# A mixture-of-experts layer without a combine stage: expert units read and add the output rows themselves

**Profile.** One profiled execution on the slowest core, in us unless ns is written; L12 is line 12 of the kernel. 1 busy time (PEld: TensorE's weight loads), 2 busy tenths in 40 slices (PEclk: granted clock), 3 DMA queues, 4 the chain that ended last, 5 costly groups with the idle time before them and its releaser, 6 DMA issues. The chain is left out here.

```text
span 3453.9 us, 64873 instructions
## 1 busy us (share of the span) xinstructions
PE 3081.6 (89%) x23334; PEld 2092.7 (61%) x23334; DVE 2698.2 (78%) x4607; ACT 2321.0 (67%) x5151; POOL 795.1 (23%) x856
## 2 busy tenths in 40 slices
PE   6875999999999999999998558999999999999980
PEld 4443344334434433344343248999999999999980
DVE  5436888898888888988885688888888887888856
ACT  2330777777778777777877457777777777777750
POOL 0001011111111111111111004444444444444420
PEclk9995999999999999999999758999999999999995
DMA  7772122121112221111120414665555555655539
GB/s 256 213 226 63 49 63 63 52 58 47 46 49 63 63 63 50 60 44 47 52 62 14 171 61 174 212 212 211 214 203 204 206 206 211 213 212 212 204 107 388
DMA packets 116997, 459.74 MB, mean 133 GB/s; under 512 B 22608, under 2 KB 24656, under 8 KB 83920
## 3 DMA queue, kind: packets, MB, share of 16 engines
q0 software_dynamic: 43872, 257.46, 21.0%
q1 hardware_dynamic: 69936, 188.81, 16.7%
q10 hardware_dynamic: 2880, 9.44, 0.7%
HBM read 343.68 MB, written 110.89 MB: 132 GB/s over the span
## 5 line engine op out<-in xcount | busy, mean ns | idle before, releaser
L608 ACT ACTIVATE probs<-scores 128x512 f32<-128x512 f32 (+3 forms) x2560 | 1227.1, 532 | 420.3 <-PE scores L753 370.8
L624 DVE TENSOR_REDUCE maxima<-fill 128x2 f32<-128x1024 f32 x768 | 908.9, 1221 | 110.7 <-PE fill L706 104.8
L1316 DVE TENSOR_TENSOR w_lo<-X,w_hi 128x512 fp32r<-128x512 f32 x852 | 575.8, 691 | 187.8 <-ACT w_hi L1265 156.2
L753 PE MATMUL scores<-Q,K 50*128 50x512 f32 (+3 forms) x2560 | 597.1, 463 | 73.2 <-ACT probs L608 51.8
L1375 PE MATMUL gu<-x_hi,w_hi 128*128 128x256 f32 x2272 | 644.5, 284 | 1.4 <-DVE x_lo L1321 1.4
L1375 PE MATMUL gu<-x_lo,w_hi 128*128 128x256 f32 x2272 | 644.4, 284 | 0.0
L1375 PE MATMUL gu<-x_hi,w_lo 128*128 128x256 f32 x2272 | 644.3, 284 | 0.0
L753 PEld LDWEIGHTS scores<-Q,K 50*128 50x128 f32 x2560 | 243.1, 186 | 644.0 <-ACT probs L608 610.5
L1265 ACT CAST w_hi<-X 128x512 fp32r<-128x512 f32 x852 | 514.1, 621 | 148.2 <-DMA X<-wi_up_in,wrow 130.6
L769 PE MATMUL acc<-probs,V 128*32 128x512 f32 (+3 forms) x5120 | 602.8, 550 | 0.9 <-POOL probs L569 0.9
L1375 PEld LDWEIGHTS gu<-x_hi,w_hi 128*128 128x128 f32 x2272 | 437.5, 193 | 1.8 <-DVE x_lo L1321 1.8
(11 more groups left out here) (199 smaller groups left out, 3830.2 us busy)
## 6 DMA issues: line engine op xcount, KB each, us to landing
qparts<-parts SPq DMA_DIRECT2D x128, 128.0 KB, 2.2
kparts<-parts SPq DMA_DIRECT2D x128, 128.0 KB, 2.3
vstore<-vst SPq DMA_DIRECT2D x16, 1024.0 KB, 4.5
Q<-qparts SPq DMA_DIRECT2D x128, 128.0 KB
K<-kparts SPq DMA_DIRECT2D x128, 128.0 KB
V<-vstore SPq DMA_DIRECT2D x16, 1024.0 KB, 16.6
yrows<-zeros SPq DMA_DIRECT2D x16, 1024.0 KB, 4.2
y_again<-yrows SPq DMA_DIRECT2D x16, 1024.0 KB, 26.9
```

Of the source, the lines that this page charges most:

```text
L608: nc.scalar.activation(probs[:, s % NP, h, c0:CH], scores[:, bank(s * QH + h, par, SB, NS * QH), c0:CH], ACT.Exp, scale=SCALE).then_inc(pr ...
L624: last = nc.vector.tensor_reduce(maxima[:, g, :, hp, t4, part], both, AXX, ALU.max)
L753: last = mm(scores[:, bank(n + a, par, SB, NS * QH), c0:CH], K[r0:r0 + KROWS, par, kt // 4, hp, kt % 4 * P:(kt % 4 + 1) * P], Q[r0:r0 + KR ...
L1316: nc.vector.tensor_tensor(w_lo[:, n % 2, i, c0:c0 + SLICE], raw[:, n % 2, i, c0:c0 + SLICE], w_hi[:, n % 2, i, c0:c0 + SLICE].bitcast(F32) ...
```

**Timings so far.**

| what | value |
|---|---|
| time, median of 3 runs | 3455.11 us (3453.28 to 3469.87) |
| the profiled execution: time, span | 3455.64 us, 3453.9 us |
| busy share of the span | PE 89%, DVE 78%, ACT 67%, POOL 23% |
| granted TensorE clock, mean | 0.942 |
| PE busy, 3280 to 3330 us | 50.00 of 50 us, clock 1.00 |
| no PE work, 3380 to 3454 us | DMA share 0.95, 392 GB/s |
| mean of one gather: rows; wi_gate; wi_up; wo | 1178; 1100; 1126; 1122 ns |
| 1980 to 2080 us (route) | PE busy 58.47 of 100 us, clock 0.59 |

**Task.**

```python
# x = x + attention(layernorm(x)); then, on xn = layernorm(x), N = 8192 rows, D = 256, F = 1024, E = 8:
probs = softmax(xn @ gate_w.T); top_p, top_e = top_k(probs, 2); top_p /= sum(top_p)
out = 0
for k in range(2):
    pos = position of each row among the rows that chose expert top_e[:, k]
    valid = pos < 1280
    disp[e, pos] = xn                       # rows of each expert, valid ones only
    y = (silu(disp @ wi_gate[e].T) * (disp @ wi_up[e].T)) @ wo[e].T
    out += where(valid, top_p[:, k] * y[top_e, pos], 0)
return x + out
```

**Change tried.** The combine stage and its table of result rows go, and with them the stores of zeros to the table during attend. Route stores the residual rows to the output itself, and stores the slot weights of all rows to a small DRAM table. For each unit GpSimd waits until the scatter of the unit before has landed, then gathers 2 x 128 weights of 4 bytes and 2 x 128 output rows of 1 KB; these four gathers stand between the gather of rows and the gathers of weights. The result copy moves from ScalarE to VectorE, where one instruction multiplies by the weight and adds the old row, and the scatter goes to the output. Slots without a row are left out by a bounds check. The four index tables are padded to 640 bytes, and the rows are numbered in the order of the output.

```diff
-                sp.dma_start(yrows[0:B * S * 2]... , zeros[:]...).then_inc(y_zeroed, 16)
...
-                    sp.dma_start(x1rows[b], X[:, b]).then_inc(x1_out, 16)
+                    sp.dma_start(out[b], X[:, b]).then_inc(x1_out, 16)
...
+                sp.wait_ge(weighed, 1)
+                sp.dma_start(wflat.rearrange("(b p j k) o -> p b (j k o)", b=B, p=P, j=J),
+                             by_row.rearrange("p (b j) k -> p b (j k)", b=B)).then_inc(weights_out, 16)
...
+                def gather_old(n):
+                    if n >= 2:
+                        pool.wait_ge(y_put, (n - 1) * UT).then_inc(passed, 1)
+                    if n >= 1:
+                        pool.wait_ge(y_out[(n - 1) % 2], 16 * UT * ((n + 1) // 2)).then_inc(passed, 1)
+                    for t in range(UT):
+                        at = n * UT + t
+                        nc.gpsimd.indirect_dma_start(
+                            out=w_slot[:, n % 2, t, 0:1], out_offset=None, in_=wflat,
+                            in_offset=bass.IndirectOffsetOnAxis(ap=wsel[:, at:at + 1].bitcast(U32), axis=0),
+                            bounds_check=2 * B * S - 1, oob_is_err=False).then_inc(old_in[n % 2], 16)
+                        nc.gpsimd.indirect_dma_start(
+                            out=old[:, n % 2, t], out_offset=None, in_=outrows,
+                            in_offset=bass.IndirectOffsetOnAxis(ap=dest[:, at:at + 1].bitcast(U32), axis=0),
+                            bounds_check=B * S - 1, oob_is_err=False).then_inc(old_in[n % 2], 16)
...
                 for n in range(UNITS):
                     if n:
                         scatter(n - 1)
                     if n + 2 < UNITS:
                         gather_x(n + 2)
+                    gather_old(n)
+                    if n + 2 < UNITS:
                         gather_w(n + 2)
...
-                    put(n, 0)          # ScalarE: nc.scalar.copy(ysb[:, n % 2, t], yp[:, t, 0:D])
...
-                    put(n, 1)
...
+                def put(n, t):         # VectorE
+                    dve.wait_ge(y_ready, n * UT + t + 1)
+                    if t == 0:
+                        dve.wait_ge(old_in[n % 2], (n // 2 + 1) * 32 * UT)
+                        at_least(dve, y_out[n % 2], (n // 2) * 16 * UT)
+                    nc.vector.scalar_tensor_tensor(out=ysb[:, n % 2, t], in0=yp[:, t, 0:D], scalar=w_slot[:, n % 2, t, 0:1],
+                                                   in1=old[:, n % 2, t], op0=ALU.mult, op1=ALU.add).then_inc(y_put, 1)
...
-                    for v, j in after:
+                    for v, j in after[:len(after) // 2]:
                         split_lo(v, j)
+                    put(n, 0)
+                    for v, j in after[len(after) // 2:]:
+                        split_lo(v, j)
+                    put(n, 1)
...
-def build_combine(nc, c, x1rows, yrows, out):
```

More of the change, by code:

```diff
@@ L48 @@
 TILES = UNITS * UT
+PADDED = -(-TILES // 32) * 32
+OUTSIDE = 1 << 16
 SLOTS = UNITS * UNIT
@@ L412, in _, with build_attend @@
                 over_batches(pe, body)
-def build_attend(nc, c, qparts, kparts, vstore, yrows):
+def build_attend(nc, c, qparts, kparts, vstore):
     X, wsum, ident = c["X"], c["wsum"], c["ident"]
@@ L437, in build_attend @@
         addend = sb("addend", [P, NC, 4, QH, J], F32)
-        ZC = C64 * 2 * D // (4 * NQ)
-        zeros = sb("zeros", [P, ZC], F32)
-        zeros_made, y_zeroed = sem("zeros_made"), sem("y_zeroed")
         scores = ps("scores", [P, SB, CH], F32)
@@ L513, in body @@
                     rows(par, NC - 1, number(q, use_of(kind, "M", NC - 1)) + 1)
-                    sp.dma_start(yrows[0:B * S * 2].rearrange("(p g r) d -> g p (r d)", p=P, g=4 * NQ)[ds(q * 4, 4)]
-                                 .rearrange("g p x -> p g x"), zeros[:].unsqueeze(1).to_broadcast([P, 4, ZC])).then_inc(y_zeroed, 16)
                     if kind != "last":
@@ L524, in _ @@
                     rows(0, g, PROLOGUE.index(("M", g, None)) + 1)
-                sp.wait_ge(zeros_made, 1)
                 each_quad(body)
-                sp.wait_ge(y_zeroed, 16 * NQ)
             @block.gpsimd
@@ L560, in _ @@
                 pool.wait_ge(maxima_set, 1)
-                nc.gpsimd.memset(zeros[:], 0.0).then_inc(zeros_made, 1)
-                pool.wait_ge(zeros_made, 1)
                 def mask(q, s):
@@ L804, in first_floats, with build_route @@
     return X.rearrange("p b j d -> p (b j d)")[:, 0:n]
-def build_route(nc, c, gate_w, wi_gate, wi_up, wo, xrows, x1rows):
+def build_route(nc, c, gate_w, wi_gate, wi_up, wo, xrows, wflat, out):
     X, ident = c["X"], c["ident"]
-    rowof, dest, wrow, W = c["rowof"], c["dest"], c["wrow"], c["W"]
+    rowof, dest, wsel, wrow, W = c["rowof"], c["dest"], c["wsel"], c["wrow"], c["W"]
     with ExitStack() as ctx:
@@ L829, in build_route @@
         row_code = sb("row_code", [P, C64], F32)
-        spare = sb("spare", [P, TILES], F32)
+        by_row = sb("by_row", [P, C64, 2], F32)
         unit_no = sb("unit_no", [P, UNITS], F32)
@@ L871, in build_route @@
         raw = first_floats(X, PIECES * KD * F).rearrange("p (i f) -> p i f", i=PIECES)
-        x1_out, w0_in = sem("x1_out"), sem("w0_in")
+        x1_out, w0_in, weighed, weights_out = sem("x1_out"), sem("w0_in"), sem("weighed"), sem("weights_out")
         gw_loaded, consts, stat_done, mv_done, std_done, rstd_done, xn_done = (sem("r_" + n) for n in
@@ L886, in _ @@
                 for b in range(B):
-                    sp.dma_start(x1rows[b], X[:, b]).then_inc(x1_out, 16)
+                    sp.dma_start(out[b], X[:, b]).then_inc(x1_out, 16)
                 for b in range(B):
                     sp.wait_ge(xn_done, b * J + J)
-                    sp.dma_start(xrows.rearrange("(p b j) d -> p b j d", b=B, j=J)[:, b],
+                    sp.dma_start(xrows.rearrange("(b p j) d -> p b j d", b=B, j=J)[:, b],
                                  xn[:, b]).then_inc(rows_out, 16)
@@ L894, in _ @@
                     sp.dma_start(raw[:, i], src[0].rearrange("p k f -> p (k f)")).then_inc(w0_in, 16)
+                sp.wait_ge(weighed, 1)
+                sp.dma_start(wflat.rearrange("(b p j k) o -> p b (j k o)", b=B, p=P, j=J),
+                             by_row.rearrange("p (b j) k -> p b (j k)", b=B)).then_inc(weights_out, 16)
                 sp.wait_ge(rows_out, 16 * B)
                 sp.wait_ge(w0_in, 16 * PIECES)
+                sp.wait_ge(weights_out, 16)
             @block.gpsimd
@@ L908, in _ @@
                                allow_small_or_imprecise_dtypes=True).then_inc(consts, 1)
-                nc.gpsimd.iota(row_no[:], pattern=[[1, C64]], base=-HALF, channel_multiplier=C64,
-                               allow_small_or_imprecise_dtypes=True).then_inc(consts, 1)
-                nc.gpsimd.iota(spare[:], pattern=[[P, TILES]], base=2 * B * S, channel_multiplier=1,
+                nc.gpsimd.iota(row_no[:], pattern=[[S, B], [1, J]], base=-HALF, channel_multiplier=J,
                                allow_small_or_imprecise_dtypes=True).then_inc(consts, 1)
@@ L918, in _ @@
                                allow_small_or_imprecise_dtypes=True).then_inc(consts, 1)
-                pool.wait_ge(consts, 11)
+                pool.wait_ge(consts, 10)
                 nc.gpsimd.affine_select(out=before[:], in_=before[:], compare_op=ALU.is_ge, fill=1.0, base=0,
@@ L924, in _ @@
             def _(act):
-                act.wait_ge(consts, 12)
+                act.wait_ge(consts, 11)
                 def deviation(b):
@@ L962, in _ @@
                 pe.wait_ge(gw_loaded, 16)
-                pe.wait_ge(consts, 12)
+                pe.wait_ge(consts, 11)
                 def body(b, more):
@@ L1047, in _ @@
                 dve.wait_ge(logits_done, B)
-                dve.wait_ge(consts, 12)
+                dve.wait_ge(consts, 11)
                 lg = logits.rearrange("p b i j e -> p (b i j) e")
@@ L1105, in _ @@
                 then(v.tensor_scalar(owner[:], owner[:], float(P), part_no[:, 0:1], ALU.mult, ALU.add))
-                then(v.tensor_copy(wrow[:], owner[:]))
+                then(v.tensor_copy(wrow[:, 0:UNITS], owner[:]))
                 other = count[:, 0]
@@ L1116, in _ @@
                 then(v.tensor_scalar(valid[:], place[:], float(CAP) + 0.5, None, ALU.is_lt))
-                then(v.tensor_tensor(W[:], W[:], valid[:], ALU.mult))
+                v.tensor_tensor(by_row.rearrange("p c k -> p k c"), W[:], valid[:], ALU.mult).then_inc(weighed, 1)
                 then(v.tensor_tensor(slot[:], eno[:], place[:], ALU.add))
@@ L1146, in _, with build_experts @@
                 then(v.tensor_scalar(tabr[:], tabr[:], float(HALF), None, ALU.add))
-                then(v.tensor_copy(rowof[:], tabr[:]))
+                then(v.tensor_copy(rowof[:, 0:TILES], tabr[:]))
+                then(v.tensor_scalar(used[:], used[:], -float(OUTSIDE), float(OUTSIDE), ALU.mult, ALU.add))
+                then(v.tensor_tensor(tabd[:], tabr[:], used[:], ALU.add))
```

(43 more changed lines are left out.)

**Predicted.** The prediction took a scatter-to-scatter loop of one expert unit, as long as TensorE's work, to bound the kernel: 3455 - 95 (end removed) + 462 (70 longer units) = 3822 us; predicted 3825 us, range 3710 to 3960, slower 0.87.

**Outcome.** The kernel now needs 8.3% more time.

The changed kernel takes 3752.36 us (median; 3746.56 to 3766.56) where the kernel before takes 3455.71 us: a ratio of 1.083, 95% interval 1.080 to 1.087, some 297 us slower. The prediction of 3825 us in a range of 3710 to 3960 us gave the direction and held the time; the point lies 73 us too high. The profiled execution has a span of 3764.8 us.

A forecast was written before the change was run, and what follows sets the result against it.

The forecast's parts named there:

- The step from rows to loop: In the 71 expert units, scatter to scatter is a 17.30 us loop with almost no slack, which the change lengthens to 23.9 us.
- The opposite case: Expert units: weights land soon enough that added gathers hide behind TensorE, only the end is lost, 3360 us; faster given 0.1.
- The saving: At the kernel's end, after the last scatter landed at 3358.4 of 3453.9 us, about 95 us go.
- the growth of a unit: Each expert unit goes from 17.3 to 23.9 us, 6.6 us more; 70 units cost 462 us.
- four gathers ahead of the weights: On GpSimd in each unit, four more indirect gathers precede the weight gathers: 4 x 1.43 = 5.7 us.
- the copy's move: The result copy goes from ScalarE to VectorE behind its splits, which ended later than ScalarE's copy began: 0.9 us a unit.
- The zero stores and the routing edits: Said to lie beside the path and to count as nothing.
- The landing wait: On GpSimd, the earlier scatter's landing, 2.4 us after issue, hides behind the two gathers of x.
- The clock: TensorE's clock may fall while it waits, putting the time above the sum of 3822 us; no size given.

**Why the prediction was right, and what it had too large.**

**The main cause.** As forecast, the change puts four more indirect gathers in front of each unit's weight gathers on GpSimd, inside a loop from scatter to scatter that was nearly as long as TensorE's work; the unit grows from 17.7 to 23.2 us over 70 intervals, 382 us, against 93 us saved at the end. With four such gathers alone added to the kernel before, and nothing else, it took 270 us more (3729.6 us in one run, for 3459.9 us). With the whole change kept and only the result copies moved ahead of the weight splits, so that the scatter doesn't wait for weights of the same unit, it took 3461.6 us, 291 us less than the changed kernel's 3752.4.

**The step from rows to loop held.** The prediction read one unit as a ring of waits (GpSimd's scatter waits for the copy, the copy stands behind casts that wait for the transfer, the transfer waits for GpSimd) and concluded that what is added to any part of the ring is added to the unit. In the changed kernel ScalarE waited 476 us for wi_gate in 65 units, where the kernel before showed 12 us of that wait in 1100 us, and the chain that ended last gives 14% of the span to the transfer of wi_up. The opposite case that the forecast named, the added gathers hidden behind TensorE and 3360 us, fell with that.

**The saving held.** About 95 us were forecast for the combine stage. From the first scatter of the last unit to the end, 99.2 us became 6.5: 92.7 us.

**The mis-sized term is the growth of a unit, 6.6 us forecast, 5.5 measured.** Over 70 units that is 462 us for 382, 80 too many. What was added was sized well: four gathers ahead of the weights, 5.7 us forecast, measured 5.7 (10.97 us from scatter to the first weight gather in the changed kernel, 5.24 with the weights gathered ahead of the old rows), and 0.9 forecast for the copy's move, which comes out at 1.1 below. The loop that they were added to was not. The forecast took it as 17.3 us long with almost no slack, from one unit with a wait in it. The mean unit before was 17.7 us, and TensorE sets it: it is busy 1000.00 of 1000 us between 2200 and 3200. The shortest parts of the loop seen in these runs, 5.24 us to the wi_gate gather (weights gathered ahead of the old rows), 1.25 to wi_up, 10.09 to the next scatter (four gathers alone), add up to an estimated 16.6 us, 1.1 under TensorE's 17.7. So of the 6.8 us added only what exceeds this room lengthens the unit: 5.7 us, to 23.4, in the middle of the stage, and 5.5 over all 70 intervals. The 23.4 us are no check of the estimate, for the parts are differences between the same runs. Nor is the room shown to have been free in the kernel before: its own parts add up to 17.7 us, with 7.15 us from scatter to the wi_up gather where the shortest parts give 6.49, because the same gathers took longer there.

**Luck in the total.** The zero stores and the routing edits were put at nothing, but up to the first scatter the profiled execution was 21.1 us later than the one before. Of these 16.3 lie ahead of the route stage, whose start varies by 18 us between the profiles of all kernels here; whether the edits have a share in the 21.1 is open. These 21 us and the 2 us by which the saving was too large hide a part of the 80: the sum of 3822 us is 56 us above the profiled 3766.6, and the point of 3825 is 73 above the median of 3752.

**The copy's move was rightly a small term, but not free here.** Alone it cost nothing (a ratio of 1.000). On top of the four gathers, with the slack gone, the way from the wi_up gather to the next scatter is 1.1 us longer (11.19 for 10.09), against 0.9 forecast. No run adds the move alone to the four gathers, so this is a difference between two kernels that differ in more.

**The landing wait stays hidden.** The forecast put it behind the two gathers of rows; the trace shows 4.5 us of wait for it between 2200 and 3700 us. The Trainium skill (DMA: Bandwidth & Descriptors, section Two DMAs through the same engine are not ordered) asks the issuing engine to wait for the first DMA's semaphore before it issues one that reads the same bytes, as the change does; no run here leaves that wait out. The order of issue decides the price of that: with the weights gathered ahead of the scatter, its landing took 7.0 us instead of 2.5, the wait grew to 225 us, and the kernel took 3500.1 us.

**The clock fell, and cost nothing that can be seen.** The forecast named it as a risk on the high side. In the unit shown TensorE stops for 3.5 us, starts again at the lower of its two levels, 1.2 GHz (0.50 of full speed), and is back at 2.4 GHz within the unit. The windows, with busy time of each engine, then granted clock, DMA share and GB/s:

```profile
2706.00:2715.00 9.00, 8.81 (x74) 8.60 (x72) 1.37 (x3) 1.14 (x2) 2.85 (x3) 1.00 0.87 327
2715.00:2718.00 3.00, 0.00 (x0) 0.00 (x0) 2.21 (x5) 2.21 (x5) 0.00 (x0) 0.84 0.28 117
2718.00:2721.00 3.00, 2.72 (x13) 2.75 (x14) 3.00 (x8) 2.83 (x8) 1.98 (x2) 0.50 0.12 44
2721.00:2724.00 3.00, 3.00 (x16) 3.00 (x16) 2.81 (x7) 1.75 (x5) 2.09 (x4) 0.52 0.27 87
2724.00:2727.00 3.00, 3.00 (x28) 3.00 (x27) 2.65 (x6) 2.40 (x7) 2.39 (x3) 1.00 0.16 44
```

From 2718 to 2724 TensorE started 29 matmuls in the 5.7 us that it was busy; at the 0.12 us from start to start that its rows show at the full clock they would take 3.5, so the slow start costs it an estimated 2.2 us in this unit. The result copies wait for the splits and not for TensorE, and ScalarE, whose casts stand in the loop, waits for the first weights for 7.3 us a unit in the mean (476 us in 65 units), so these 2.2 us lie beside the loop. No run changes the clock alone; this is read from the rows. The Trainium skill (TensorE: Matmul & The Clock Gate, section HAM oscillation — how this bites in real kernels) describes this for matmul loops that wait for DMA: each burst starts at the low clock and pays for it. The trace agrees on the clock, and not on the price in this kernel.

**What was not obtained.** No order that was tried brings the 93 us home: copies ahead of the splits 3461.6 us (19.0 us a unit), weights ahead of the scatter 3500.1, weights ahead of the old rows 3595.7. There is a second loop of one unit that the change makes: scatter, gathers of the old rows, their landing, copy, scatter. By the waits it sets the unit in the last two: with the weights ahead of the old rows the copy waited 260.6 us in 52 units for rows that landed behind the weights, and with the weights ahead of the scatter it waited 314.3 us, and the gathers of old rows 225.1 us for the scatter's landing. With the copies ahead of the splits the rows show late weights, a wait for TensorE at the copy and waits for the landing side by side; which of them ends that unit is left open. So is how much of the remaining 1.3 us over TensorE's 17.7 is the added gathers' load itself.

**What to carry to other kernels.**

Where an engine issues transfers in program order, look for the ring that goes from one issue through landing and use back to the next issue, and compare its length with the bottleneck engine's time per iteration, as a mean over many iterations: only what exceeds the slack costs, but it then costs in every iteration. Work taken from a stage of its own and put into such a ring can cost more than the stage did (5.5 us x 70 against 93 us). A read of what the previous iteration wrote closes a ring of its own.

**What the runs showed of the hardware.**

An indirect gather's time on GpSimd hardly follows its bytes here. In the unit shown, from start to start: 128 rows of 8 KB (wi_gate) 1.26 us, 128 weights of 4 bytes 1.31 and 1.56 us, 128 rows of 1 KB 1.63 and 1.44 us. The Trainium skill (Perfetto Trace Analysis, section GPSIMD Engine Instruction) advises to time GpSimd by the spacing of starts, which is done here; in these rows the spacing is the duration plus 0.30 us.

The same gather of wi_gate took 1.10 us in the mean in the kernel before and 0.96 in the changed one (2200 to 3200 us), against an expected equal cost. With the four gathers alone it already took 0.95, and with the copy on VectorE alone 1.03; why is left open.

A scatter of 128 rows of 1 KB landed 2.5 us after its issue in the median of the changed kernel, where the DMA share was 0.12 around it (2718 to 2721 us), and 7.0 us after it with 3 MB of weights issued right ahead.
